# Fusion block on one core: expert weight products in the embedding stage instead of the attention groups

**Profiler page.** The page is one execution under the profiler, slowest core; times in us unless marked ns, Lnnn a source line. Parts: engine busy times, 40 slices in busy tenths (PEclk is TensorE's granted clock), DMA queues, the critical chain, the costliest instruction groups (busy, mean ns, idle before and its releaser), DMA issues.

```text
span 832.4 us, 17191 instructions
## 1 busy us (share of the span) xinstructions
PE 770.1 (93%) x5135; PEld 680.0 (82%) x5135; DVE 572.9 (69%) x1577; ACT 345.2 (41%) x841; POOL 399.0 (48%) x431
## 2 busy tenths in 40 slices
PE   5886499999999999999999999869999999999997
PEld 4765389999999999999999999857777777777774
DVE  2587356675667656765666666537888888888884
ACT  3643334333333333333333333214545555555553
POOL 1435144352435334442544344104676767666776
PEclk9999699998999999998999999968999999999999
DMA  9620031142222421433224213200000000000000
GB/s 299 247 76 0 1 67 39 49 128 70 54 82 73 120 60 31 117 72 95 48 62 126 67 31 107 51 1 7 17 16 19 19 19 15 19 19 19 13 20 22
DMA packets 84368, 49.82 MB, mean 60 GB/s; under 512 B 71829, under 2 KB 78575, under 8 KB 83311
## 3 DMA queue, kind: packets, MB, share of 16 engines
q1 hardware_dynamic: 84338, 49.45, 21.9%
HBM read 28.12 MB, written 4.52 MB: 39 GB/s over the span
## 4 chain that ended last, share of the span: by engine, by line
PE 68%; DVE 16%; issue 8%; ACT 3%; SPq 2%; POOL 1%; DMA 1%; DVEq 1%; POOLq 0%; ACTq 0%
PE psum L411 17%; PE psum L413 17%; PE psum L412 17%; PE psum L565 7%; PE psum L503 3%; DVE normed L1100 2%; PE psum L493 2%; DVE gtmp L1313 2%; DVE gtmp L1311 1%; ACT feat L697 1%; PE psum L441 1%; DMA xs<-in_x_t 1%; PE psum L523 1%; SPq L319 1%; DVE x_l L1280 1%
## 5 line engine op out<-in xcount | busy, mean ns | idle before, releaser
L959 POOL TENSOR_TENSOR kbd<-kt,masks 128x1024 fp32r<-128x1024 f32 x64 | 121.2, 1895 | 25.6 <-DVE kt L1143 24.8
L411 PE MATMUL psum<-me_hi,x_h 128*128 128x512 f32 (+1 forms) x280 | 119.5, 427 | 0.1
L883 ACT ACTIVATE scaled<-psum,gtmp 128x256 f32<-128x256 f32 (+1 forms) x210 | 88.0, 470 | 62.0 <-DVE gtmp L1317 34.0
L412 PE MATMUL psum<-me_hi,x_l 128*128 128x512 f32 (+1 forms) x280 | 110.9, 396 | 0.0
L413 PE MATMUL psum<-me_lo,x_h 128*128 128x512 f32 (+1 forms) x280 | 110.8, 396 | 0.0
L697 ACT ACTIVATE pt_hi<-psum 128x512 fp32r<-128x512 f32 x64 | 38.2, 597 | 150.7 <-PE psum L503 150.7
L411 PE MATMUL psum<-vbd,pt_hi 128*128 128x80 f32 x256 | 75.5, 295 | 5.3 <-DVE pt_lo L1166 5.3
L978 POOL TENSOR_TENSOR xg_lo<-feat,xg_hi 128x552 fp32r<-128x552 f32 x16 | 21.7, 1358 | 117.8 <-ACT xg_hi L697 117.8
L413 PE MATMUL psum<-vbd,pt_hi 128*128 128x80 f32 x256 | 73.4, 287 | 0.0
L412 PE MATMUL psum<-vbd,pt_lo 128*128 128x80 f32 x256 | 73.0, 285 | 0.0
L1015 POOL TENSOR_TENSOR of_l<-feat,of_h 128x256 fp32r<-128x256 f32 (+1 forms) x35 | 29.9, 855 | 83.7 <-ACT of_h L697 83.7
(11 more groups left out here) (145 smaller groups left out, 2422.6 us busy)
## 6 DMA issues: line engine op xcount, KB each, us to landing
win_s<-in_w_in SPq DMA_DIRECT2D x16, 512.0 KB, 3.6
wout_s<-in_w_out SPq DMA_DIRECT2D x8, 1024.0 KB, 6.3
qbd<-qt SPq DMA_DIRECT2D x128, 64.0 KB, 2.2
vbd<-vnat SPq DMA_DIRECT2D x128, 64.0 KB, 2.2
xs<-in_x_t SPq DMA_DIRECT2D x9, 768.0 KB, 7.1
out<-hid SPq DMA_DIRECT2D x69, 64.0 KB, 1.9
hid<-in_base SPq DMA_DIRECT2D x1, 1792.0 KB, 12.0
wout_s<-in_w_patch SPq DMA_DIRECT2D x1, 768.0 KB
```

Source lines behind the costliest of these rows:

```text
L411: mm(dst, l_hi, r_hi, start=start, stop=False)
L412: mm(dst, l_lo, r_hi, start=False, stop=False)
L883: nc.scalar.activation(scaled[0:rows, e - DVE_E, :], psum[0:rows, e2, (e % 2) * D:(e % 2 + 1) * D], ACT.Copy, scale=gtmp[0:rows, 6 + j, e: ...
L959: nc.gpsimd.tensor_tensor(out=kbd[:, t % 2].rearrange("p a (h k) -> p a h k", h=HG), in0=k, in1=mask, op=ALU.mult).then_inc(kbd_ready, 1)
```

**Timings so far.**

- median of 3 runs: 838.86 us (835.81 to 842.46)
- profiled execution: time, span: 834.24 us, 832.4 us
- busy: PE, PEld: 770.1 us (93%), 680.0 us (82%)
- busy: DVE, POOL, ACT: 572.9 us (69%), 399.0 us (48%), 345.2 us (41%)
- mean granted clock of TensorE: 0.942
- PE busy in 300 to 400 us (attention): 99.37 us of 100
- share of the DMA engines, 0 to 40 us: 0.80
- expert products (L565), 256 instructions: 62.8 us busy, 389 ns each

**Task.**

```python
h = patches @ W + b;  h = concat([class_token, h]) + pos_emb      # 36 patches of 768 values
h = concat([h, txt], axis=1)                                       # (64, 69, 256)
h = h + attention(layernorm(h))        # 16 heads of 16, softmax(q k / 4 + slope * rel), then W_O
xt = layernorm(h);  logits = xt @ w_gate.T
gates = softmax over the two largest of the 8 logits
for e in range(8):                      # no nonlinearity between the two products
    y = y + gates[:, e:e + 1] * ((xt @ w_in[e].T) @ w_out[e].T)
h = h + y
```

**Patch.** All 16 records are made in the embedding stage: record 0 before the first patch tile, then one after the first tile of a quad and, in quads 1 to 5, one more after its second tile, by the list `RECORDS_IN`; the last two follow the ninth quad. Their weights get two buffers each and are loaded in that stage. The products, their copies to `me_hi` and the subtractions that give `me_lo` leave the attention groups. All quads of the embedding stage are written out, no longer looped. The low parts of the patches, patch weights and attention weights lie at the addresses of the raw tensors that they are made from. The position table has 38 rows with a wider selection matrix, in place of 3 rows for each tile. The mathematics stays the same.

```diff
 TILES = (S + 1) // 2
 PATCH_TILES = NPATCH // 2
 XSLOT = 6
+NPOS = NPATCH + 2
+RECORDS = E * DC
+RECORDS_IN = {0: (1,), 1: (2, 3), 2: (4, 5), 3: (6, 7), 4: (8, 9), 5: (10, 11), 6: (12,), 7: (13,), 8: ()}
+RECORDS_LAST = (14, 15)
 HC = H // DC
...
         feat_flat = feat[:].rearrange("p c b t -> p c (b t)")
-        wqkv_hi, wqkv_lo = sb("wqkv_hi", [P, DC, 3 * D], F32R), sb("wqkv_lo", [P, DC, 3 * D], F32R)
-        wo_hi, wo_lo = sb("wo_hi", [P, DC, D], F32R), sb("wo_lo", [P, DC, D], F32R)
-        wg = sb("wg", [P, DC, 2 * E], F32R)
+        with nc.sbuf_tensor("raw_qkv", [P, DC, 3 * D], F32) as raw_qkv, nc.sbuf_tensor("raw_o", [P, DC, D], F32) as raw_o:
+            pass
+        wqkv_lo, wo_lo = sb("wqkv_lo", [P, DC, 3 * D], F32R), sb("wo_lo", [P, DC, D], F32R)
+        wqkv_hi, wo_hi = sb("wqkv_hi", [P, DC, 3 * D], F32R), sb("wo_hi", [P, DC, D], F32R)
+        raw_g, wg = sb("raw_g", [P, DC, E]), sb("wg", [P, DC, 2 * E], F32R)
         wg_hi, wg_lo = wg[:, :, 0:E], wg[:, :, E:2 * E]
...
+        me_hi, me_lo = sb("me_hi", [P, DC, E, D], F32R), sb("me_lo", [P, DC, E, D], F32R)
         early = ExitStack()
-        wp = wout_s[:, 0:KP]
+        with nc.sbuf_tensor("xs", [P, XSLOT, KP, P], F32) as xs, nc.sbuf_tensor("wp", [P, KP, D], F32) as wp:
+            pass
+        xl, wp_lo = esb("xl", [P, XSLOT, KP, P], F32R), esb("wp_lo", [P, KP, D], F32R)
+        xh, wp_hi = esb("xh", [P, XSLOT, KP, P], F32R), esb("wp_hi", [P, KP, D], F32R)
+        posb_s = esb("posb_s", [NPOS, D])
+        sel_s = esb("sel_s", [NPOS, (PATCH_TILES + 1) * P])
+        win_s = esb("win_s", [P, 2, JC, P])
+        wout_s = esb("wout_s", [P, 2, JC, D])
-        me_hi, me_lo = sb("me_hi", [P, DC, E, D], F32R), sb("me_lo", [P, DC, E, D], F32R)
...
             def load_x(n):
-                sp.dma_start(xs[:, 2 * n:2 * n + 2], x_t[2 * n:2 * n + 2].rearrange("i p c t -> p i c t")
-                             ).then_inc(x_in[n], 16)
-            sp.dma_start(wp, w_patch).then_inc(w_in_sem, 16)
-            sp.dma_start(posb_s[:], posb).then_inc(w_in_sem, 16)
-            sp.dma_start(sel_s[:], sel).then_inc(w_in_sem, 16)
+                slot = n % PB
+                sp.dma_start(xs[:, 2 * slot:2 * slot + 2],
+                             x_t[2 * n:2 * n + 2].rearrange("i p c t -> p i c t")).then_inc(x_in[slot], 16)
+            def load_win(r):
+                sp.dma_start(win_s[:, r % 2], w_in[r]).then_inc(win_in[r % 2], 16)
+            def load_wout(e):
+                sp.dma_start(wout_s[:, e % 2], w_out[e]).then_inc(wout_in[e % 2], 16)
+            load_win(0)
+            load_wout(0)
+            sp.dma_start(wp[:], w_patch).then_inc(w_in_sem, 16)
             load_x(0)
+            sp.dma_start(posb_s[:], posb).then_inc(pos_in, 16)
+            sp.dma_start(sel_s[:], sel).then_inc(pos_in, 16)
             sp.dma_start(hid[:, PATCH_TILES:PATCH_TILES + 2, :], base[0:2 * P].rearrange("(i p) d -> p i d", p=P)
                          ).then_inc(first_base_in, 16)
+            load_win(1)
             sp.dma_start(ident[:], ident_d).then_inc(c_in, 16)
             load_x(1)
+            load_wout(1)
+            sp.dma_start(hid[:, PATCH_TILES + 2:LAST, :], base[2 * P:(LAST - PATCH_TILES) * P].rearrange(
+                "(i p) d -> p i d", p=P)).then_inc(base_in, 16)
+            sp.dma_start(hid[0:B, LAST, :], base[(LAST - PATCH_TILES) * P:]).then_inc(base_in, 16)
+            sp.wait_ge(me_ready, 1)
+            load_win(2)
+            load_x(2)
+            sp.wait_ge(me_ready, 2)
+            load_wout(2)
+            load_win(3)
+            sp.wait_ge(emb_ready, 1)
+            load_x(3)
             sp.dma_start(raw_qkv[:], w_qkv).then_inc(wq_in, 16)
             sp.dma_start(raw_o[:], w_o).then_inc(wq_in, 16)
             sp.dma_start(raw_g[:], w_g).then_inc(wq_in, 16)
-            sp.dma_start(hid[:, PATCH_TILES + 2:LAST, :], base[2 * P:(LAST - PATCH_TILES) * P].rearrange(
-                "(i p) d -> p i d", p=P)).then_inc(base_in, 16)
-            sp.dma_start(hid[0:B, LAST, :], base[(LAST - PATCH_TILES) * P:]).then_inc(base_in, 16)
-            load_x(2)
-            sp.wait_ge(wp_lo_ready, 1)
-            sp.dma_start(win_s[:], w_in[0]).then_inc(exp_in, 16)
-            sp.dma_start(wout_s[:], w_out[0]).then_inc(exp_in, 16)
-            with sp.Fori(1, PATCH_TILES // XSLOT) as r:
-                for n in range(XSLOT // 2):
-                    sp.wait_ge(xl_ready, r * XSLOT + (2 * n + 2 - XSLOT))
-                    sp.dma_start(xs[:, 2 * n:2 * n + 2],
-                                 x_t[bass.ds(r * XSLOT + 2 * n, 2)].rearrange("i p c t -> p i c t")
-                                 ).then_inc(x_in[n], 16)
+            for n in range(1, QUADS):
+                for r in RECORDS_IN[n]:
+                    sp.wait_ge(me_ready, r + 1)
+                    if r == RECORDS_IN[n][-1]:
+                        sp.wait_ge(emb_ready, n + 1)
+                        if n + PB < QUADS:
+                            load_x(n + PB)
+                    if r % 2 and (r + 3) // 2 < E:
+                        load_wout((r + 3) // 2)
+                    if r + 2 < RECORDS:
+                        load_win(r + 2)
             def spread_q(g, slot):
                 free = held(sp, g * GS + (slot + 1 - GS))
...
-            def load_expert(g, par, e):
-                sp.wait_ge(me_ready, g + 1)
-                if par == 0:
...
-                    sp.dma_start(wout_s[:], w_out[bass.ds(e + 1, 1)].rearrange("e p j d -> p (e j) d")
-                                 ).then_inc(exp_in, 16)
...
                 return mm(dst, l_hi, r_lo, start=False, stop=stop)
-            def position(tile):
-                if isinstance(tile, int):
-                    return posb_s[:, tile, :]
-                return posb_s[:, bass.ds(tile, 1), :].rearrange("p o d -> p (o d)")
-            def embed(n, slot):
-                after(pe, emb_read, n - (PB - 1))
-                for j in range(2):
-                    dst = embed_bank(slot)[:, j, :]
-                    mm(dst, sel_s[:, 0, :], position(n * 2 + j), start=True, stop=False)
-                    pe.wait_ge(xl_ready, n * 2 + (j + 1))
-                    for c in range(KP):
-                        last = mm3(dst, xh[:, 2 * slot + j, c, :], xl[:, 2 * slot + j, c, :],
-                                   wp_hi[:, c, :], wp_lo[:, c, :], False, c == KP - 1)
-                last.then_inc(emb_ready, 1)
+            def embed(n, j):
+                slot = n % PB
+                if j == 0:
+                    after(pe, emb_read, n - (PB - 1))
+                dst = embed_bank(slot)[:, j, :]
+                tile = n * 2 + j
+                mm(dst, sel_s[:, tile * P:(tile + 1) * P], posb_s[:], start=True, stop=False)
+                pe.wait_ge(xl_ready, n * 2 + (j + 1))
+                for c in range(KP):
+                    last = mm3(dst, xh[:, 2 * slot + j, c, :], xl[:, 2 * slot + j, c, :],
+                               wp_hi[:, c, :], wp_lo[:, c, :], False, c == KP - 1)
+                if j:
+                    last.then_inc(emb_ready, 1)
+            def record(r):
+                e, half = r // DC, r % DC
+                pe.wait_ge(win_in[r % 2], 16 * (r // 2 + 1))
+                pe.wait_ge(wout_in[e % 2], 16 * (e // 2 + 1))
+                after(pe, me_done, r - 1)
+                for j in range(JC):
+                    last = mm(me_bank(r), win_s[:, r % 2, j, :], wout_s[:, e % 2, j, :], start=j == 0,
+                              stop=j == JC - 1)
+                last.then_inc(me_ready, 1)
             def turn(n, others=(P, P)):
...
                                                    normed[0:r, j, c * P:(c + 1) * P], ident[0:r, 0:r])
                 last.then_inc(normed_used, 1)
-            pe.wait_ge(w_in_sem, 48)
-            mm(psum[:, CLASS_BANK, 0:D], sel_s[:, 1, :], position(PATCH_TILES), start=True, stop=True
+            record(0)
+            pe.wait_ge(pos_in, 32)
+            mm(psum[:, CLASS_BANK, 0:D], sel_s[:, PATCH_TILES * P:], posb_s[:], start=True, stop=True
                ).then_inc(class_ready, 1)
             pe.wait_ge(wp_lo_ready, 1)
-            for n in range(PB):
-                embed(n, n)
+            for n in range(QUADS):
+                embed(n, 0)
+                for r in RECORDS_IN[n][0:1]:
+                    record(r)
+                embed(n, 1)
                 if n == 0:
                     pe.wait_ge(c_in, 80)
                 else:
                     turn(n - 1)
-            with pe.Fori(1, ROUNDS) as r:
-                for n in range(PB):
-                    embed(r * PB + n, n)
-                    turn(r * PB + (n - 1))
+                for r in RECORDS_IN[n][1:]:
+                    record(r)
+            for r in RECORDS_LAST:
+                record(r)
             turn(QUADS - 1, (B,))
...
                                    True, True)
                 last.then_inc(tpv_ready, 1)
```

(159 more changed lines are left out.)

**Estimate beforehand.** TensorE was taken to set the pace in attention and to be lengthened in the embedding stage: about 31 us more there against 28 us given back, from 838.9 us before, gave 842 us, range 826 to 858 us.

**After the run.** Change in run time: +2.8%.

The kernel takes 863.21 us (855.06 to 867.01, four runs) against 838.9 us before: ratio 1.0275, 95% interval 1.0191 to 1.036. The profiled execution of the changed kernel took 855.06 us, the fastest of its four; its span is 20.9 us longer than the one before.

The account below looks back on a forecast made before the run.

Parts of the forecast that it names:

- 28 us back: Attention groups: 16 groups return 16 x 1.58 = 25 us from t == 3, with the first halves about 28 us.
- 31 us more: Embedding stage: TensorE's work of 124 us, where it ended at about 95 us, plus some 2 us of waits: about 31 us.
- the price of a record: Embedding stage: each record costs TensorE about 3.16 us; the first is hidden behind loads, the other fifteen add 47 us.
- the begin of the tiles: Embedding start: 1.5 MB ahead of the patch weights delays them from 7.19 us by 4.5 us; tiles begin at about 16 us.
- Half of each record filled a wait: Attention, t == 2: the products fill TensorE's wait for VectorE's pt_lo, so perhaps 0.2 us of 1.58 us is saved.
- The tiles and the turning: Embedding stage: 18 tiles of 2.97 us from start to start take 53 us, turning nine quads about 8 us.
- the idle time would take up only part of the products: Embedding stage: TensorE's idle time, waiting for VectorE's and ScalarE's norms, takes up only part of the 47 us.
- The other side that the prediction named: Attention: the t == 2 wait shrinks with the group, both stretches are saved, 50 us come back, time about 820 us.

**Why the prediction was wrong.**

A record is one of the 16 expert products; four of its eight matrix products stood at t == 2 of an attention group and four at t == 3, each time ahead of `weigh`, which needs VectorE's pt_lo.

**Main cause.** The 16 records cost their full time on TensorE in the embedding stage, and less than half of it came back in attention. From the first tile on, the fifteen records took 53.6 us; 14.4 us of TensorE's 18.2 us of idle time there took in a part, and the other work ran some 7 us shorter, so that this stretch grew by 32.1 us. A later start added 10.8 us. Attention gave back 21.4 us. Together 42.9 - 21.4 = 21.5 us by the traces, 24 us by the medians. Two runs show the two sides: with one product of eight made, the embedding stage ended 20.7 us earlier, and with only the half at t == 3 left out of the kernel before, attention took 431.5 us, about the same as with all products moved (431.3 us).

**The steps that failed.** The prediction had 28 us back and 31 us more, a loss of 3 us. Three of its terms were too favourable, and by the traces they make the whole miss: attention's return (28 us, measured 21.4), the price of a record (3.16 us, measured 3.55) and the begin of the tiles (16 us, measured 21.3). In the first and the last the mechanism was wrong in part; in the second only the size.

**Half of each record filled a wait: right.** The prediction said that the products at t == 2 stand where TensorE waits for VectorE's pt_lo anyway. After the change it waits 1.28 us there. With only that half left out, the two quarters of a group in which it stood fell by 0.1 us, from 9.4 to 9.3 us at the full clock (2.4 GHz). That kernel as a whole was 5.2% slower, with the mean granted clock of attention at 0.84 instead of 0.93.

**28 us back from attention: too much, 21.4 us.** The prediction took the half at t == 3 as saved in full, 16 x 1.58 = 25 us, and hoped for 3 us from the other. With the half at t == 3 left out alone, a group at the full clock fell by 1.2 us and not by 1.58 us, and a wait of 0.63 us for pt_lo, rare before, came up in every group. With both halves gone it fell by 1.6 us, from 26.4 to 24.8 us. That makes 25 us in all, and it matches one half of a record only by chance. The groups as they ran, with their time at the lower clock, took 27.15 us on average before and 25.69 us after, 1.46 us less.

**"The tiles begin at about 16 us": 21.3 us.** It was worked out from the 1.5 MB of weights ahead of the patch weights, and these came sooner than that: the patch weights at 8.85 us, against 11.7 us estimated. What held TensorE until 20.27 us was another load, which the diff shows and the prediction put at nothing: the selection matrix had grown from 3 KB in 3 rows to 361 KB in 38 rows, and it moved at about 50 GB/s. The row from which the prediction read the arrival of the patch weights names the old selection matrix as the load that ended the wait. Padded to 48 rows, the new matrix came 6.0 us earlier, and the kernel took 1.0187 instead of 1.0275 times the kernel before, some 7 us less, with intervals that overlap.

**A record at 3.16 us: too small, 3.55 us.** The prediction took the distance from the first product of a half to the start of the next work in attention, 1.58 us, twice. But that start is shown while the half still runs: the half from 319.90 us lasts 1.93 us, to 321.83 us, and the next work starts at 321.48 us. So the distance is too short for the price of the whole. In the embedding stage a record holds TensorE for 3.55 us; the fifteen took 53.6 us instead of 47 us.

**"About 31 us" for the embedding stage against 42.9 us measured** is the sum of these: 5.3 us for the start and 6.6 us for the records. The tiles and the turning, 61 us in the prediction, took 62.5 us. That the idle time would take up only part of the products was right.

**The range** ended at 858 us, 5 us under the median. The other side that the prediction named, that both halves of a record come back in attention, did not happen.

**What to carry to other kernels.**

Work that is moved out of a stage returns only what the next waits there don't take: look for the operand that the following instruction waits for, and when it arrives. Work that is moved into a stage costs its time less the idle time that the receiving engine has there, counted from the first tile; here 18 us of idle time met 53.6 us of products, and 14.4 us of it took them in. Cost every load that a diff reshapes by its rows as well as its bytes, above all at the start, where nothing covers it.

**What the runs showed of the hardware.**

A load's shape can set its speed. 361 KB in 38 rows moved at 39 to 58 GB/s with 9 to 18% of the DMA engines' time in use; 456 KB in 48 rows left no such gap, with 406 GB/s on the queue at the time. The Trainium skill, page "DMA: Bandwidth & Descriptors", section "Why a DMA increments its semaphore by 16 and not by 1", says that a DMA uses the largest number of engines up to 16 that divides the slowest dimension of both sides: 2 for 38 rows, 16 for 48. The traces agree: two engines of 16 are an eighth, and the share in use was 0.09 to 0.18.

Less work can make TensorE slower. With the four products at t == 2 left out of each group of the kernel before, the mean granted clock in attention fell from 0.93 to 0.84, and attention took 497.5 instead of 452.7 us, although at the full clock that group was no longer than before. With the four at t == 3 left out instead it was 0.95, and the changed kernel, which lacks all eight and waits for pt_lo at the same place, kept 0.93. What sets the first apart was not found, and no run separates its possible causes.
